# Attention scores from whole fp32 queries and keys on the two row halves

### What does this kernel compute?

```python
kx = jnp.repeat(k, N_REP, axis=1)
vx = jnp.repeat(v, N_REP, axis=1)
a_s = jax.nn.softmax(jnp.einsum('bhtd,bhsd->bhts', q, kx) * scale, axis=-1)
out_s = jnp.einsum('bhts,bhsd->bhtd', a_s, vx)
logits = jnp.einsum('bhtd,bhsd->bhts', q, kx) * scale
logits = jnp.where(allowed[None, None], logits, -jnp.inf)   # the window of 64
a_w = jnp.nan_to_num(jax.nn.softmax(logits, axis=-1))
out_w = jnp.einsum('bhts,bhsd->bhtd', a_w, vx)
out = (stacked * gates[:, :, None, :, None]).sum(axis=3).reshape(B, T, H * D)
```

### What does the change do?

The score of a unit becomes one plain fp32 product for each half. The keys are stored as two parts in memory as before; GpSimd adds them into a whole `kf` once per 32 units. The splitting of the queries on ScalarE and GpSimd is gone, and TensorE reads the loaded `qf` itself; the load of the next queries waits for the scores in place of the split, and comes later in the queue's order.

```diff
                 def load_k(z):
                     g, b = z // 2, z % 2
+                    if z >= 2:
+                        sp.wait_ge(k_whole, z - 1)
...
                     if y >= 2:
-                        sp.wait_ge(q_lo, y - 1)
+                        sp.wait_ge(s_ready, 8 * (y - 1))
...
                 for y in range(NB + 2):
-                    if y + 2 < NB:
-                        load_q(y + 2)
                     if 1 <= y < NB + 1:
                         store_r(y - 1)
                         load_c(y - 1)
                         load_r(y - 1)
+                    if y + 2 < NB:
+                        load_q(y + 2)
                     if y < NB and y % 4 == 3 and y // 4 + 2 < 2 * HKV:
-                        sp.wait_ge(s_ready, 8 * (y + 1))
                         load_k(y // 4 + 2)
...
                     if u % 8 == 0:
-                        pe.wait_ge(q_lo, u // 8 + 1)
+                        y = u // 8
+                        pe.wait_ge(qf_in[y % 2], 64 * (y // 2 + 1))
                     if u % 32 == 0:
-                        pe.wait_ge(k_in[b], 64 * (u // 64 + 1))
+                        pe.wait_ge(k_whole, u // 32 + 1)
                     need(pe, exp_done, u - 1)
-                    for k in range(6):
-                        half = k % 2
+                    for half in range(2):
                         rows = slice(D * half, D * half + D)
-                        q_part, k_part = ((0, k_hi), (0, k_lo), (1, k_hi))[k // 2]
-                        lhs = qa[rows, hf, q_part, h, (j % 4) * P:(j % 4 + 1) * P]
-                        ins = pe.matmul(ps[:, 2 * (u % 2) + half, :], lhs, k_part[rows, b, :], start=(k < 2), stop=(k >= 4))
+                        lhs = qf[rows, hf, h, (j % 4) * P:(j % 4 + 1) * P]
+                        ins = pe.matmul(ps[:, 2 * (u % 2) + half, :], lhs, kf[rows, b, :], start=True, stop=True)
                     ins.then_inc(s_ready, 1)
...
-                def q_high(y):
-                    act.wait_ge(qf_in[y % 2], 64 * (y // 2 + 1))
-                    need(act, s_ready, 8 * (y - 1))
-                    act.activation(qa[:, y % 2, 0], qf[:, y % 2], ACT.Copy).then_inc(q_hi, 1)
...
-                def q_low(y):
-                    pool.wait_ge(q_hi, y + 1)
-                    pool.tensor_tensor(qa[:, y % 2, 1], qf[:, y % 2], f32(qa[:, y % 2, 0]), ALU.subtract).then_inc(q_lo, 1)
+                def key_whole(z):
+                    pool.wait_ge(k_in[z % 2], 64 * (z // 2 + 1))
+                    need(pool, s_ready, 32 * (z - 1))
+                    pool.tensor_tensor(kf[:, z % 2], k_hi[:, z % 2], k_lo[:, z % 2], ALU.add).then_inc(k_whole, 1)
...
-                    if q % 2 == 0 and q // 2 + 1 < NB:
-                        q_low(q // 2 + 1)
+                    if q % 8 == 5 and q // 8 + 1 < 2 * HKV:
+                        key_whole(q // 8 + 1)
```

More of the change, by code:

```diff
@@ L995, in attention_phase @@
             qf_in = [sem(f"qf_in{n}", c) for n in range(2)]
-            q_hi = sem("q_hi", c)
-            q_lo = sem("q_lo", c)
             k_in = [sem(f"k_in{n}", c) for n in range(2)]
+            k_whole = sem("k_whole", c)
             s_ready = sem("s_ready", c)
@@ L1047, in load_k @@
                             src = k_scr[g // 4, b, part, 32 * (g % 4):32 * (g % 4) + 32, :, cols].rearrange("i e t -> (i e) t")
-                            sp.dma_start(f32(dst[D * half:D * half + D, b]), src).then_inc(k_in[b], 16)
+                            sp.dma_start(dst[D * half:D * half + D, b], src).then_inc(k_in[b], 16)
                 def load_q(y):
@@ L1190, in copy_t @@
                     act.activation(pt_view(v, half), t_view(half), ACT.Copy).then_inc(t_free[half], 1)
-                def q_high(y):
-                    act.wait_ge(qf_in[y % 2], 64 * (y // 2 + 1))
-                    need(act, s_ready, 8 * (y - 1))
-                    act.activation(qa[:, y % 2, 0], qf[:, y % 2], ACT.Copy).then_inc(q_hi, 1)
-                q_high(0)
                 for r in range(NR + TAIL):
@@ L1210, in _ @@
                         copy_t(v + 1, 0)
-                    if u % 8 == 0 and live(u + 8):
-                        q_high(u // 8 + 1)
                     if live(u) and u % 4 == 2:
@@ L1319, in final @@
                     pool.tensor_tensor(o_t[:, y % 2], o_t[:, y % 2], c_sb[:, y % 2], ALU.add).then_inc(o_ready, 1)
-                def q_low(y):
-                    pool.wait_ge(q_hi, y + 1)
-                    pool.tensor_tensor(qa[:, y % 2, 1], qf[:, y % 2], f32(qa[:, y % 2, 0]), ALU.subtract).then_inc(q_lo, 1)
-                q_low(0)
+                def key_whole(z):
+                    pool.wait_ge(k_in[z % 2], 64 * (z // 2 + 1))
+                    need(pool, s_ready, 32 * (z - 1))
+                    pool.tensor_tensor(kf[:, z % 2], k_hi[:, z % 2], k_lo[:, z % 2], ALU.add).then_inc(k_whole, 1)
+                key_whole(0)
                 for q in range(NQ):
@@ L1487, in build @@
     with ExitStack() as qk_room:
-        qa = sb("qa", [P, 2, 2, 2, CH], F32R, qk_room)
-        k_hi = sb("k_hi", [P, B, CH], F32R, qk_room)
-        k_lo = sb("k_lo", [P, B, CH], F32R, qk_room)
+        k_hi = sb("k_hi", [P, B, CH], F32, qk_room)
+        k_lo = sb("k_lo", [P, B, CH], F32, qk_room)
+        kf = sb("kf", [P, B, CH], F32, qk_room)
+        sb("room_qk", [P, 3072], F32, qk_room)
     wo_raw = sb("wo_raw", [P, H * D // P, DM], F32)
```

### What did one profiled run look like?

One profiled execution on the slowest core, in us unless ns is written; L12 is line 12 of the kernel. 1 busy time (PEld: TensorE's weight loads), 2 busy tenths in 40 slices (PEclk: granted clock), 3 DMA queues, 4 the chain that ended last, 5 costly groups with the idle time before them and its releaser, 6 DMA issues. The chain is left out here.

```text
span 2304.7 us, 39560 instructions
## 1 busy us (share of the span) xinstructions
PE 2160.4 (94%) x14689; PEld 1579.8 (69%) x14689; DVE 1768.1 (77%) x2738; ACT 1415.7 (61%) x2471; POOL 1078.0 (47%) x1348
## 2 busy tenths in 40 slices
PE   3899998878999599999999999999999999999988
PEld 3777776666776366666666666666666666666667
DVE  8867765604887688888888888888888888888655
ACT  1234343401333578787787878887878878787643
POOL 0000001404443466666666666666666666666500
PEclk7699998977999799999999999999999999999999
DMA  2100000772444222221221221222222212221255
GB/s 78 37 1 1 1 0 33 195 175 87 174 169 188 84 66 61 66 80 61 66 70 60 76 70 57 75 68 63 70 66 70 69 60 68 66 70 52 79 181 189
DMA packets 117851, 184.63 MB, mean 80 GB/s; under 512 B 30752, under 2 KB 39328, under 8 KB 117152
## 3 DMA queue, kind: packets, MB, share of 16 engines
q1 hardware_dynamic: 108960, 165.37, 23.2%
q10 hardware_dynamic: 8704, 16.78, 1.9%
HBM read 120.16 MB, written 61.93 MB: 79 GB/s over the span
## 5 line engine op out<-in xcount | busy, mean ns | idle before, releaser
L1232 DVE TENSOR_REDUCE nmax<-ps 128x1 f32<-128x1024 f32 x512 | 623.9, 1219 | 59.4 <-PE ps L1127 53.5
L1190 ACT ACTIVATE pt<-ps 128x512 f32<-128x512 f32 x768 | 461.3, 601 | 220.9 <-PE ps L1135 213.2
L1182 ACT ACTIVATE prob<-ps,nmax 128x1024 f32<-128x1024 f32 x512 | 571.4, 1116 | 8.7 <-DVE wl L1235 8.5
L1135 PEld LDWEIGHTS ps<-ident_sb,prob 128*128 128x128 f32 x4096 | 438.9, 141 | 195.0 <-issue 156.0
L1135 PE MATMUL ps<-ident_sb,prob 128*128 128x128 f32 x4096 | 560.7, 280 | 4.5 <-ACT pt L1190 4.5
L1151 PE MATMUL ps<-pt,v_all 128*64 128x256 f32 x4096 | 498.3, 385 | 0.9 <-DVE pt L1256 0.9
L1127 PE MATMUL ps<-k_hi,qa 64*128 64x512 f32 x2048 | 395.8, 422 | 22.5 <-POOL qa L1323 13.2
L1151 PEld LDWEIGHTS ps<-pt,v_all 128*64 128x64 f32 x4096 | 271.8, 136 | 154.3 <-issue 42.5
L1256 DVE COPY pt<-ps 128x512 f32<-128x512 f32 x256 | 177.1, 692 | 160.5 <-PE ps L1135 160.3
L1314 POOL TENSOR_TENSOR prob<-prob,wl 128x192 f32<-128x192 f32 (+1 forms) x512 | 278.5, 577 | 10.0
L1127 PEld LDWEIGHTS ps<-k_hi,qa 64*128 64x128 f32 x2048 | 195.1, 186 | 104.1 <-issue 43.9
(11 more groups left out here) (155 smaller groups left out, 3214.2 us busy)
## 6 DMA issues: line engine op xcount, KB each, us to landing
qf<-q_scr SPq DMA_DIRECT2D x256, 128.0 KB, 2.8
q_scr<-q_ab SPq DMA_DIRECT2D x32, 512.0 KB, 3.0
c_scr<-c_st ACTq DMA_DIRECT2D x32, 512.0 KB, 2.7
c_sb<-c_scr SPq DMA_DIRECT2D x64, 256.0 KB, 2.9
r_sb<-r_scr SPq DMA_DIRECT2D x128, 128.0 KB, 2.9
o_scr<-o_t SPq DMA_DIRECT2D x64, 256.0 KB, 2.0
o<-o_scr SPq DMA_DIRECT2D x64, 256.0 KB, 3.0
kx<-k_scr SPq DMA_DIRECT2D x32, 256.0 KB, 11.8
```

What stands on the lines that cost most here:

```text
L1135: ins = pe.transpose(ps[:, 4 + half, (cc % 4) * P:(cc % 4 + 1) * P], prob[:, v % NU, cc * P:(cc + 1) * P], ident[:])
L1182: act.activation(prob[:, u % NU], ps[:, s0:s0 + 2, :].rearrange("p a n -> p (a n)"), ACT.Exp, bias=nmax[:, u % NU:u % NU + 1], accum_out=s ...
L1190: act.activation(pt_view(v, half), t_view(half), ACT.Copy).then_inc(t_free[half], 1)
L1232: dve.tensor_reduce(nmax[:, u % NU:u % NU + 1], src, X, ALU.max, negate=True).then_inc(max_done, 1)
```

### What were the times without the change?

| | |
|---|---|
| median of three runs | 2306.65 us (2303.1 to 2307.3) |
| profiled execution, its own time | 2306.76 us |
| its span | 2304.7 us |
| TensorE matmul busy, share of the span | 2160.4 us, 94% |
| VectorE busy | 1768.1 us, 77% |
| ScalarE busy | 1415.7 us, 61% |
| GpSimd busy | 1078.0 us, 47% |
| GpSimd, the rests of the queries (line 1323) | 64 operations, 152.1 us |
| TensorE idle ahead of its first score | 13.21 us |
| TensorE idle ahead of all score products with `k_hi` | 22.5 us |

### Faster or slower?

New time over old: 1.0359, so slower.

The changed kernel takes 2388.74 us (median of four runs, 2388.08 to 2389.2) against 2306.77 us for the kernel before (median of four too, 2303.1 to 2307.3): 82.0 us more, a ratio of 1.0359 with a 95% interval of 1.0341 to 1.0377. The profiled execution took 2388.91 us, its span is 2386.9 us.

The account below looks back on a forecast made before the run. The prediction took TensorE to bound the attention, with only the score products' length counting: about 0.33 us more in each of 256 rounds, 84 us on top of the kernel before. It forecast 2390 us, range 2345 to 2435, slower 0.93.

Parts of the forecast that it names:

- TensorE sets the pace: In the attention, TensorE was taken as busy for all 300.00 us of the stretch shown, so only the score products' length counts.
- the relief of ScalarE and GpSimd: In the attention, the splitting of the queries that ScalarE and GpSimd lose was forecast to be worth nothing by itself.
- The price of a plain fp32 product: Scores of two units on TensorE: forecast at 1.88 to 2.12 us in place of 1.60 us, about 0.33 us more.
- The upper bound: Scores of two units priced from the compressed branch's two fp32 products at 1.06 us: 2.12 us, a round growing 0.52 us.
- hidden weight loads: In the scores, consecutive pairs should hide more weight loads than the compressed branch's lone pair; so about 0.33 us was taken.
- The halves run side by side: In the scores, two fp32 products, one per half, were priced like the compressed branch's same shape, 1.06 us a unit.
- The ramp: TensorE's wait of 13.21 us ahead of the first score was forecast to change little, key addition replacing the query split.
- The sum: Growth of the attention's rounds: 72 to 133 us over 256 rounds, taken as 84 us from about 0.33 us each.
- The way to a time that isn't slower: In scores, gapless fp32 halves take under 0.80 us a pair and ramp waits go: some 2295 us; faster 0.04, same 0.03.

### Why was the prediction right?

The main cause of the measured 82.0 us is the length of the score products on TensorE. A round of the attention takes two units, each of them 128 queries of one head against 1,024 keys, which lie in two halves on two row halves of TensorE's array. The scores of a round take 1.92 us in plain fp32 against 1.59 us as three fp32r products each (medians), 0.33 us more in each of 256 rounds, on an engine that is busy through every round shown.

- **TensorE sets the pace, and the relief of ScalarE and GpSimd is worth nothing.** Shown, to within some 5 us. TensorE is busy for all 300.00 us of a stretch before and after. With the splitting of the queries put back beside the changed kernel, 59.9 us more on ScalarE and 147.9 us more on GpSimd, it took 2385.9 us against 2388.74 us, 1.035 and 1.0359 of the kernel before. With three fp32r products again but all of the new data path kept, it took 2304.95 us, as the kernel before (2304.59 us on that chip). ScalarE's waits for TensorE are 392.8 us where there were 213.2, and 334.1 us with the splitting put back: the work taken from ScalarE, some 60 us, came back as 59 us of waiting, and the rest of the added waiting came with the longer rounds.
- **The price of a plain fp32 product was read from the compressed branch and from the value products: 1.88 to 2.12 us for two units, taken as 1.93.** Measured: 1.92 us. The upper bound was two lone pairs of the compressed branch (one fp32 product on each half) at 1.06 us each. A lone pair contains two recorded steps of 0.43 us and the two ends of its group, about 0.10 us each; two units in a row pay four steps but the ends only once. The forecast gave hidden weight loads as the reason why a row of pairs is cheaper. The records agree in so far as the later loads, 0.19 us each, lie under steps of 0.43 us; but the first four loads take 0.30 us in the lone pair and in the row of two alike, and what the ends of a group consist of was not tried. So the price is shown, and its stated reason only in part.
- **The halves run side by side in plain fp32.** Shown. With the second half left out, the scores still took 1.92 us and the kernel 2383.8 us (one run).
- **The ramp, the wait of TensorE ahead of its first score, changes little.** It is 13.6 us, now until GpSimd has added the two parts of the keys; before it was 13.21 us, until the queries were split.
- **The sum.** 84 us were forecast from 0.33 us per round. From the first score product to the last the profiled execution took 84.0 us longer; its whole span grew by 82.2 us only, mostly because the phases ahead, which the change leaves alone, let the first score start 2.5 us sooner. That the point of 84 us came so close to the 82.0 us between the medians is partly luck: the rows gave 72 to 133 us, and 0.33 us was chosen inside that range by the argument of the hidden loads, with no number of its own.
- **The way to a time that isn't slower**, a pair of fp32 halves without a gap in less than the 0.80 us that a unit's three pairs of fp32r products took, was closed: the steps themselves, without the ends of a group, come to 0.86 us per unit.

Side by side on both halves, a whole fp32 product costs 0.86 us in steps and an fp32r product 0.23 us, for the same 512 columns: 3.7 to one. Replacing three by one must then lose here. At a granted clock of 1.00, which is 2.4 GHz here, 0.86 us is four cycles for each column and 0.23 us a little over one. The Trainium skill's page "FP8 and Floating Point Precision", section "TensorE Precision Notes", says that a true fp32 product is four passes through the array; the measured four cycles for each column agree with it.

### What carries over to other kernels?

Count TensorE's time in steps that the trace already has, by type, not in the number of products: in this kernel one whole fp32 product costs 3.7 fp32r products of the same shape, so at that ratio a split into three is the cheaper one wherever TensorE binds and the splitting lies in the slack of other engines. When an operation's price is taken from another place of the same trace, separate the ends of a group from the steps inside it: a lone pair of 1.06 us overstated the 0.96 us per unit of a row of two, whose inner steps start 0.43 us apart where the two of the lone pair start 0.53 us apart. Work taken from an engine that waits for the binding one turns into longer waits, not into time: 60 us of work put back on ScalarE made its wait 59 us shorter and moved the time by less than the noise. And when a price per round matches the whole difference, check it against the stage alone: here the scores' stage grew by 84.0 us and the span by 82.2 us, as the phases ahead of it ended sooner.

### What did the runs show of the hardware?

A group of fp32 products on one row half (64 rows, 512 columns) takes as long as the same group on both halves, 1.92 us for two units. So with plain fp32 the second half of the array is free, and leaving it out gains nothing. With fp32r no run left a half out; a pair of halves takes 0.23 us a step there, as long as a single fp32r product of 128 rows and 512 columns in the query phase (702.71 to 702.94 us in the kernel before).

A group of products pays about 0.20 us on top of its steps where TensorE changes from one kind of product to another, in plain fp32 (1.92 us for four steps of 0.43) as in fp32r (1.60 us for six steps of 0.23).
